# One attention sequence of 24 items, with the single-head layer as its guest

## The chip, the cores and the metric

The kernel runs on one core of a Trainium2 chip. The metric is the device time of one execution in microseconds (us). The five engines of the core are named as in the profile: PE is TensorE's matmul, PEld its weight loads, DVE is VectorE, ACT ScalarE, POOL GpSimd, SP SyncE, which here only issues transfers.

## What is computed

Four transformer layers work on `x` (8 batches of 56 tokens of 128 features), a long context `ctx` (8 x 1500 x 128) and a condition `cond` (8 x 128). Layer 0 is cross attention from `x` to `ctx` with 16 heads; layer 1 attends to `ctx` with a single head and mixes three experts; layers 2 and 3 each have self-attention of 16 heads, cross attention to `ctx` with 16 heads and a two-layer MLP. The reference, cut:

```python
# layer 0: 16 heads of 8, adaptive layer norm (scale, bias from silu(cond)) on x and on ctx
x = x + softmax(q @ k.T / sqrt(8)) @ v @ Wp + bp
# layer 1: one head of 128
nx = layer_norm(x) * gamma + beta
evidence = softmax((nx @ Wq) @ (ctx @ Wk).T / sqrt(128)) @ (ctx @ Wv)
combined = concat([nx, evidence, cond broadcast over the tokens])       # 384 features
router_probs = softmax(combined @ router_W + router_b)                  # 3 experts
h = silu(combined @ e_w1[e] + e_b1[e])                                  # 256 features, e = 0..2
routed = sum over e of router_probs[e] * (h[e] @ e_w2[e] + e_b2[e])
g = sigmoid(silu(combined @ gate_w1 + gate_b1) @ gate_w2 + gate_b2)
x = x + g * (routed @ out_w + out_b)
# layers 2 and 3 (six modulations from silu(cond) each)
x = x + gate_a * (self_attention(modulate(layer_norm(x))) @ W_proj + b_proj)
x = x + cross_attention(layer_norm(x), ctx) @ W_cproj + b_cproj
x = x + gate_m * (gelu(modulate(layer_norm(x)) @ W1 + b1) @ W2 + b2)
```

## The kernel before

The work is eight batches in each of three layers with a long cross attention of 16 heads (0, 2 and 3). One batch of one such layer is an *item*. The class `Attention` runs a list of items as a pipeline: in *period* p every engine works on three items. For item p it forms scores (PE step `S`, 12 chunks of 125 keys, into `score_ps`), takes exponentials (ACT step `E`, `prob_sb`) and sums over the values (PE step `PV`, into `oacc_ps`). For item p+1 it forms the scores once more only to take their maxima (PE steps `M0.0` to `M2.7`, DVE reduces each). For item p+2 it turns and projects the context into keys and values (PE `T`, `K`, `V`; where the layer normalizes its context, POOL first makes `hat_sb`; such an item is called *hat* in the code, layers 0 and 2 have it). The keys are split in three bf16 parts and sent by transfers to the rows of `kstack` that each head needs (18 per item, issued by SP, steps `s0.0` to `s2.2`). At the start of a period DVE copies the sums of the item before into `o_sb` (step `O`); their 24 copies mark the periods in the trace.

The order on each engine within a period is a written list (`template`, one for hat items and one for others). Into it *guests* are inserted: a `Half` is the dense work of four batches (224 columns) after one layer and before the next, as a sequence of named steps on each engine. The table `GUESTS` says, for each guest, engine and period, behind which step of the list each of its steps stands: `y:PV4` in `('pe', 8)` puts `y` behind `PV4` in PE's order of period 8. Engines execute their orders strictly in order and wait on semaphores. Results on PE go through a ring of three PSUM banks, `ring_ps`, shared by attention and guests; a step waits until the engine that takes the earlier content of its bank is done. `BANKS` writes out the bank of each step.

Before the change there are two such sequences. The first, `a0`, has the 8 items of layer 0 and no guest. Then a serial middle follows, at full width (448 columns, all eight batches): projection and layer norm, the class `Evidence` (layer 1's attention, four pairs of batches: scores for a pair of batches in `score_ps`, DVE takes the row maximum, ACT the exponential, PE transposes the probabilities and sums over the context), the experts (`Dense`), layer 2's self-attention (`Own`) and its queries. While it waits, PE issues products of the identity with a constant matrix (`keep_busy`), whose results nobody reads. The second sequence, `a1`, has 16 items (8 of layer 2, 8 of layer 3), with the four guests e2a, e2b (end of layer 2 and self-attention of layer 3, for batches 0 to 3 and 4 to 7) and e3a, e3b (end of layer 3). Products in f32 appear as two records each.

Of the kernel before, what the change touches and what calls it, by code (L numbers as in the profile page):

```python
# [73 lines left out]
MOD = {m[0]: n for n, m in enumerate(MODS)}  # L74

# [32 lines left out]
BUFFERS = 3  # L108
# [22 lines left out]
def wait_all(eng, *needs):  # L131
# [4 lines left out]
    for ticks, value in most.items():  # L136
# [8 lines left out]
OWN_PAD = 4 * OWN_ROWS * GW  # L145


GUESTS = {'e2a': {('act', 4): 'u0:E6 u1:E6 sq0:K2 u2:E8 u3:E8 sq1:E8 t0:E9 t1:E9 y:E11',
# [38 lines left out]
         ('dve', 15): 'e.xc:OTT e.sq:OTT e.vs:OTT e.xh:OTT e.scaled:OTT e.shifted:OTT',  # L187
         ('dve', 16): 'in0:OTT in1:OTT h0:OTT h1:OTT gated:OTT x:OTT',
         ('pe', 12): 'proj:M0.2',
         ('pe', 15): 'e.mean:S4 e.var:S7 e.rep:S10 u0:PV5',  # L190
# [2187 lines left out]
```

## Time and profile before

| | before |
|---|---|
| three runs | 888.56, 883.29, 888.12 us (median 888.12) |
| profiled execution | 883.98 us, span 882.2 us |
| PE busy | 795.9 us, 90% |
| DVE, ACT, POOL busy | 593.2 (67%), 503.2 (57%), 393.2 us (45%) |
| copies of an item's sums | first at 89.9 us, last at 857.0 us |
| layer 0's last full period ends | 213.6 us |
| first period of the second sequence starts | 467.0 us |

The span runs from the first to the last instruction; the profiled execution lies 1.8 us above its span. A share of busy time is a mean over stages that have different limits, so the stages are read one by one: the stretches below are cut at copies of an item's sums and at the borders of the middle.

### The profile page before, as it was taken

The numbers are of one execution on the slowest core, as the hardware profiler recorded it, in microseconds if no ns is written. First come the engines' busy times: TensorE is split into PE (matmuls) and PEld (weight loads), VectorE is DVE, ScalarE is ACT, GpSimd is POOL, SyncE is SP. The second block draws the span as 40 slices with busy tenths as digits, with TensorE's granted clock in tenths as the row PEclk, the third lists the DMA queues.
The fourth block names the chain that finished last, engine by engine and source line by source line (L and its number), as shares of the span: only waits on it lengthen the run. The fifth ranks groups of instructions, "written<-read, shape, count | busy, mean of one in ns | idle before, by whom it ended". The sixth has DMA issues, their size and how long they took to land.

```text
span 882.2 us, 23060 instructions
## 1 busy us (share of the span) xinstructions
PE 795.9 (90%) x9613; PEld 534.1 (61%) x9613; DVE 593.2 (67%) x1301; ACT 503.2 (57%) x786; POOL 393.2 (45%) x519
## 2 busy tenths in 40 slices
PE   6659999999989988687599999999999899999996
PEld 4336667777656634365167777767766676666763
DVE  7947877777623266454667777876778768777834
ACT  8337777776612220343077776666667656666663
POOL 7764766663000500752856666752335505333000
PEclk9689999999999999898689999999999999999999
DMA  8795545436935200440924454433452443543200
GB/s 213 195 232 124 139 112 141 133 91 199 316 118 161 65 20 1 142 108 15 223 63 130 126 141 125 122 89 108 135 162 83 130 131 89 156 130 97 57 3 10
DMA packets 82171, 106.71 MB, mean 121 GB/s; under 512 B 11502, under 2 KB 75758, under 8 KB 81812
## 3 DMA queue, kind: packets, MB, share of 16 engines
q1 hardware_dynamic: 81492, 104.62, 43.2%
q8 instruction: 76, 1.25, 0.6%
q10 hardware_dynamic: 576, 0.63, 0.3%
q14 instruction: 27, 0.22, 0.1%
HBM read 41.37 MB, written 0.23 MB: 47 GB/s over the span
## 4 chain that ended last, share of the span: by engine, by line
PE 72%; DVE 14%; POOL 6%; ACT 4%; issue 2%; DMA 2%; SPq 0%; DVEq 0%; POOLq 0%; ACTq 0%
PE ring_ps L589 14%; PE oacc_ps L614 14%; PE score_ps L603 12%; PE ring_ps L573 7%; PE ring_ps L566 6%; DVE max_sb L707 4%; PE ring_ps L559 3%; PE ring_ps L1644 2%; DMA kstack<-part_sb 2%; DVE tok L1411 1%; PE score_ps L1491 1%; PE ring_ps L579 1%; POOL hat_sb L773 1%; POOL kstack L2002 1%; ACT prob_sb L686 1%
## 5 line engine op out<-in xcount | busy, mean ns | idle before, releaser
L707 DVE TENSOR_REDUCE max_sb<-ring_ps 128x1 f32<-128x500 f32 x576 | 365.9, 672 | 104.0 <-PE ring_ps L589 101.6
L686 ACT ACTIVATE prob_sb<-score_ps 125x896 f32<-125x896 f32 x288 | 255.3, 921 | 85.3 <-PE score_ps L603 84.7
L589 PE MATMUL ring_ps<-kstack,qstack 128*128 128x500 bf16 x576 | 200.4, 391 | 25.9 <-DMA kstack<-part_sb 11.1
L782 POOL TENSOR_TENSOR key_sb<-key_sb,part_sb 128x500 f32<-128x500 f32 x72 | 82.0, 1140 | 189.5 <-ACT key_sb L668 188.9
L603 PEld LDWEIGHTS score_ps<-qstack,kstack 128*128 128x128 bf16 (+1 forms) x2304 | 139.2, 102 | 42.8 <-issue 11.7
L603 PE MATMUL score_ps<-qstack,kstack 128*128 128x112 bf16 (+1 forms) x2304 | 158.2, 215 | 3.1 <-ACT prob_sb L686 2.3
L614 PE MATMUL oacc_ps<-prob_sb,val_sb 125*32 125x168 f32 (+1 forms) x3456 | 139.5, 294 | 0.9 <-ACT prob_sb L686 0.6
L614 PEld LDWEIGHTS oacc_ps<-prob_sb,val_sb 125*32 125x32 f32 x3456 | 97.5, 109 | 49.0 <-issue 19.6
L589 PEld LDWEIGHTS ring_ps<-kstack,qstack 128*128 128x128 bf16 x576 | 51.1, 99 | 90.3 <-DVE max_sb L707 33.6
L787 POOL TENSOR_TENSOR part_sb<-key_sb,part_sb 128x500 bf16<-128x500 f32 x72 | 82.5, 1146 | 5.6
L773 POOL TENSOR_SCALAR hat_sb<-nat_sb,norm_now 125x128 f32<-125x128 f32 x184 | 81.4, 459 | 1.7
L668 ACT ACTIVATE part_sb<-ring_ps,vec_sb 128x500 bf16<-128x500 f32 x72 | 49.0, 680 | 23.7 <-PE ring_ps L566 23.0
L674 ACT COPY val_sb<-ring_ps 125x384 f32<-125x384 f32 x72 | 34.5, 479 | 48.4 <-PE ring_ps L573 48.4
L573 PE MATMUL ring_ps<-w_sb,ctxT_sb 128*125 128x128 f32 x384 | 53.6, 288 | 5.2 <-ACT key_sb L668 2.4
L573 PEld LDWEIGHTS ring_ps<-w_sb,ctxT_sb 128*125 128x125 f32 x384 | 49.6, 198 | 9.7 <-ACT key_sb L668 3.4
L566 PE MATMUL ring_ps<-ctxT_sb,w_sb 128*128 128x500 f32 x96 | 49.6, 608 | 1.2 <-DVE max_sb L707 0.7
L668 ACT ACTIVATE key_sb<-ring_ps,vec_sb 128x500 f32<-128x500 f32 x72 | 48.8, 678 | 0.0
L1688 POOL TENSOR_TENSOR tok_rstd<-tok_var,minus_half 112x4 f32<-112x4 f32 x4 | 4.1, 1034 | 99.7 <-DVE tok_var L1702 99.6
L785 POOL CAST part_sb<-key_sb 128x500 bf16<-128x500 f32 x72 | 43.4, 603 | 4.5
L688 ACT CAST qstack<-ring_ps 2x448 bf16<-2x448 f32 x24 | 12.5, 521 | 49.9 <-PE ring_ps L579 49.9
L559 PE MATMUL ring_ps<-ident,hat_sb 125*128 125x125 f32 x192 | 31.8, 296 | 7.8 <-POOL hat_sb L773 6.8
L759 POOL TENSOR_TENSOR norm_now<-norm_now,minus_half_keys 125x12 f32<-125x12 f32 x16 | 36.7, 2292 | 1.3
(301 smaller groups left out, 1003.2 us busy)
## 6 DMA issues: line engine op xcount, KB each, us to landing
kstack<-part_sb SPq DMA_DIRECT2D x432, 125.0 KB, 2.4
nat_sb<-ctx_nat SPq DMA_DIRECT2D x20, 672.0 KB
qstack<-qpart_sb SPq DMA_DIRECT2D x60, 112.0 KB, 2.3
nat_sb<-ctx_T SPq DMA_DIRECT2D x8, 750.0 KB, 4.4
w_sb<-ctx_nat SPq DMA_DIRECT2D x5, 672.0 KB
w_sb<-weights SPq DMA_DIRECT2D x1, 3268.5 KB, 13.5
kstack<-ctx_T SPq DMA_DIRECT2D x4, 750.0 KB, 13.7
nat_sb<-ctx_nat SPq DMA_DIRECT2D x20, 78.0 KB
```

The costliest lines, as they stand in the source:

```text
L559: last = pe.transpose(ps[:, c * CK:(c + 1) * CK], hat_sb[:, j * CJ + c, :], ident[0:CK, 0:CK])
L566: last = pe.matmul(ps[:, 0:KB], layer.wkey, self.context_T(i)[:, j * KB:(j + 1) * KB], start=True, stop=True)
L573: last = pe.matmul(ps[0:CK, c * D:(c + 1) * D], self.context_T(i)[:, k0:k0 + CK], layer.wval, start=True, stop=True)
L589: last = pe.matmul(ps[:, 0:KB], queries(p, n, D), kstack[:, u, p, j * KB:(j + 1) * KB], start=True, stop=True)
L603: last = pe.matmul(score_ps[0:window(c), c % 2, p // 4, at:at + 2 * LQ], kstack[:, u, p, c * CK:c * CK + window(c)], queries(p, n), start= ...
L614: return pe.matmul(oacc_ps[tile * GW:(tile + 1) * GW, at:at + nh * LQ], val_sb[0:CK, u, c, g * GW:(g + 1) * GW], prob_sb[0:CK, c % PROBS, ...
L668: return act.activation(dst, src, ACT.Identity, bias=layer.bkey)
L686: return act.activation(dst, score_ps[0:CK, c % 2, :, 0:HALF], ACT.Exp)
L707: return dve.tensor_reduce(max_sb[:, p, j:j + 1], ring_ps[:, self.bank[f"{i}.{name}"], 0:KB], AX.X, ALU.max)
L773: last = pool.tensor_scalar(hat_sb[:, c, :], nat_sb[0:CK, u, c, :], norm_now[:, 1, c:c + 1], norm_now[:, 0, c:c + 1], ALU.add, ALU.mult)
L782: return pool.tensor_tensor(rest, rest, part_sb[:, 0, cols], ALU.subtract)
L787: return pool.tensor_tensor(part_sb[:, 2, cols], rest, part_sb[:, 1, cols], ALU.subtract)
```

## The change

The two sequences become one of 24 items, and the serial middle goes. What it did is done by two new guests, e0a (batches 0 to 3, in periods 4 to 7) and e0b (batches 4 to 7, in periods 8 to 10), of the class `First`, which is a `Half` with another head: projection of layer 0, layer 1's attention and experts, then layer 2's self-attention. A small guest `pre` makes the modulations of layers 2 and 3 in period 0, the products of the condition with layer 1's weights in period 3, sends the second part of the weights in period 2 and clears buffers on POOL in period 0. The guests e2a to e3b move to periods 12 to 24 and get new places.

In `First` the two pairs of batches of a half overlap: the second pair's scores run while the first pair's softmax is under way. The context for layer 1 comes in 12 pieces per half (6 of `ctx` transposed, 500 keys of two batches each, for the scores; 6 as it lies, for the sums), two transfers of 256 KB each, through three buffers: two in `ev_in`, one in `tok`. A piece waits until PE has used the piece three places earlier; the first three of e0a are sent in period 0. PE forms the first two experts' products ahead of the router's. In every `Half` the split keys of the self-attention (six transfers) are now issued by ACT instead of SP, and ACT's copies `y` and `m.y` are dropped, DVE reading PSUM itself.

```diff
-        a0 = Attention("att0", [(layer0, n) for n in range(B)], EARLY_L0, {})
-        a1 = Attention("att1", [(l, n) for l in (layer2, layer3) for n in range(B)], EARLY_L2,
-                       {B: next_queries(halves[0]), B + HB: next_queries(halves[1])}, halves, BANKS)
+        before = Before(GUESTS.get("pre", {}))
+        e0a = First("e0a", 0, longs, "3", "L2", GUESTS.get("e0a", {}))
+        e0b = First("e0b", 1, longs, "7", "L2", GUESTS.get("e0b", {}), e0a)
+        guests = [before, e0a, e0b, e2a, e2b, e3a, e3b]
+        a0 = Attention("att", [(l, n) for l in (layer0, layer2, layer3) for n in range(B)], EARLY_L0,
+                       {B + HB * i: next_queries(g) for i, g in enumerate((e0a, e0b, e2a, e2b))}, guests, BANKS)
...
             for p in a0.periods(-2):
                 a0.run("pe", pe, p)
 
-            d = d1
...
-            d.product(pe, "proj", [(w("L0_Wp"), o_t)])
...
-            evi.tensor(pe, lambda eng: eng.wait_ge(d1.dve.sem, d1.dve.after("qk")), later_modulations)
...
-            for e in range(E_N):
-                keep_busy(pe, 0 if e else 12)
-                pe.wait_ge(d.dve.sem, d.dve.after(f"h{e}1"))
-                d.product(pe, f"o{e}", [(w("L1_e_w2", 2 * e + r), hidden[2 * e + r]) for r in range(2)])
...
-            for p in a1.periods():
-                a1.run("pe", pe, p)
...
+            def keys_sent(self, act, part):
+                act.wait_ge(*self.after("dve", f"k.{part}"))
...
+                stack_keys(act, half_kpart, part, own_keys[:, 0:PAIRS * HT].rearrange("r (p k) -> r p k", p=PAIRS),
+                           slice(0, HT), self.keys_in)
...
+            def evidence_scores(self, pe, k, j):
+                ps = self.ring(pe, f"s{k}{j}")
...
+                block, loaded = self.part(NJ * k + j)
+                pe.wait_ge(*loaded)
+                for t in range(2):
+                    at = (2 * k + t) * LQ
+                    last = pe.matmul(ps[64 * t:64 * t + 64, 0:KB], ev_q[:, at:at + 64], block[:, t, 0:KB], start=True, stop=True,
+                                     skip_group_check=True)
...
+            def scores_kept(self, act, k, j):
+                act.wait_ge(*self.after("dve", f"mx{k}{j}"))
+                return self.done("act", act.copy(ev_sc[k][:, j * KB:(j + 1) * KB], self.ps(f"s{k}{j}")[:, 0:KB]), f"c{k}{j}")
...
+            def head_sync(self, sp):
+                for index in range(12):
+                    block, (into, _) = self.part(index)
+                    if index >= EV_SLOTS:
+                        sp.wait_ge(*self.after("pe", self.taken_in(index - EV_SLOTS)))
...
+         ('pe', 4): 'proj:M0.2 e.mean:K0 e.var:M0.4 e.rep:K1 eq:PV1 eqk:S6 s00:M1.3 s01:M1.3 s02:M1.3 s10:M2.0 s11:PV3 '
+                    's12:PV3 pt00:PV3 pt01:PV3 u00:S9 pt02:S9 u01:M2.2 u02:M2.3 pt10:M2.3 pt11:M2.3 ut0:M2.3 u10:S11 '
+                    'pt12:S11 u11:S11 u12:M2.5 ut1:PV4 ev:V1 w0:MTa w1:MTa lA:MTa lB:MTa w2:MTa',
```

How the instructions move, at three places. First PE's order where layer 1's scores are formed. Before, in the middle, they stand alone: L1491 are the scores of a pair of batches, L1512 the transposes of the probabilities, L1527 the sums, L353 the products that keep PE busy, L2044 the modulations.

```order
L1491 MATMUL score_ps<-part_sb,tok 64x500
L2044 MATMUL score_ps<-cond_silu,w_sb 128x8 x12
L353 MATMUL ring_ps<-ident,mean_mat 128x512 x3
L1512 MATMUL ring_ps<-ident,key_sb 125x128 x12
L1491 MATMUL score_ps<-kstack,tok 64x500 x6
L1527 MATMUL oacc_ps<-nat_sb,hat_sb 64x128 x24
L353 MATMUL ring_ps<-ident,mean_mat 128x512 x2
L1512 MATMUL ring_ps<-ident,key_sb 125x128 x12
```

Of the change, the same work on PE in period 4 (e0a): L1560 are layer 1's scores, L1570 its transposes, L1582 its sums; L667 are the maxima's products of the attention, L681 its scores, L692 its sums.

```order
L644 MATMUL ring_ps<-ctxT_sb,w_sb 128x500
L667 MATMUL ring_ps<-kstack,qstack 128x500
L1560 MATMUL ring_ps<-ev_in,ev_q 64x500 x4
L1560 MATMUL ring_ps<-tok,ev_q 64x500 x2
L667 MATMUL ring_ps<-kstack,qstack 128x500
L692 MATMUL oacc_ps<-prob_sb,val_sb 32x168 x8
L692 MATMUL oacc_ps<-prob_sb,val_sb 32x112 x4
L667 MATMUL ring_ps<-kstack,qstack 128x500
L681 MATMUL score_ps<-qstack,kstack 128x112 x8
L667 MATMUL ring_ps<-kstack,qstack 128x500
```

The products that kept PE busy are gone, and between one block of layer 1's scores and its transposes stand steps of the attention. All of it now goes through the ring of three banks, where before the scores had `score_ps` and the sums `oacc_ps` to themselves.

Second, SP's order. Before, in a plain period, the 18 key parts of an item (L380) stand between the context's loads (L361, L362).

```order
L380 DMA kstack<-part_sb 16x8x500 x18
L361 DMA nat_sb<-ctx_nat 112x1536
L362 DMA nat_sb<-ctx_nat 13x1536
L380 DMA kstack<-part_sb 16x8x500 x18
L361 DMA nat_sb<-ctx_nat 112x1536
```

Of the change, SP in period 4: L457 are the key parts, L1801 and L1803 the pieces of context for layer 1.

```order
L457 DMA kstack<-part_sb 16x8x500 x6
L1801 DMA ev_in<-ctx_T 128x500 x4
L1801 DMA tok<-ctx_T 128x500 x2
L457 DMA kstack<-part_sb 16x8x500 x3
L1803 DMA ev_in<-ctx_nat 125x512 x4
L1803 DMA tok<-ctx_nat 125x512 x2
L457 DMA kstack<-part_sb 16x8x500 x3
L1803 DMA ev_in<-ctx_nat 125x512 x4
L1803 DMA tok<-ctx_nat 125x512 x2
L457 DMA kstack<-part_sb 16x8x500 x6
```

Eighteen transfers of layer 1 stand in three bundles of six between the eighteen key parts.

Third, ACT's order in period 5, where the six transfers of the self-attention's keys (L457, `w_sb<-tok`) now stand; before, six rows `L380 DMA w_sb<-w_sb 16x8x224` stood on SP. L764 are the attention's exponentials, L1233 the guest's query blocks, L752 and L753 the attention's values.

```order
L1233 COPY qpart_sb<-w_sb 64x4x56
L457 DMA w_sb<-tok 16x8x224 x3
L1233 COPY qpart_sb<-w_sb 64x4x56
L764 ACTIVATE prob_sb<-score_ps 125x896
L752 COPY val_sb<-ring_ps 125x4x4x24
L753 COPY val_sb<-ring_ps 125x4x2x16
L457 DMA w_sb<-tok 16x8x224 x3
L764 ACTIVATE prob_sb<-score_ps 125x896 x2
```

The transfers stand among the exponentials, so ACT issues them in its own order.

## Rows read from the trace of the kernel before

**Rows 1.** Stretches of the span: busy us and instructions by engine; clock, DMA share

```profile
core 0: us, PE busy (x) PEld busy (x) DVE busy (x) ACT busy (x) POOL busy (x), PEclk, DMA share, GB/s
...
213.60:249.00 35.40, 31.52 (x536) 22.39 (x535) 18.55 (x43) 22.22 (x28) 0.00 (x0) 1.00 0.89 298
249.00:302.00 53.00, 50.73 (x401) 32.74 (x400) 17.03 (x40) 12.85 (x20) 6.99 (x3) 0.94 0.37 103
302.00:344.00 42.00, 36.85 (x116) 16.77 (x115) 27.94 (x42) 6.07 (x11) 7.25 (x2) 0.96 0.15 37
344.00:426.00 82.00, 57.72 (x662) 38.10 (x661) 37.60 (x51) 26.02 (x47) 42.11 (x57) 0.87 0.31 86
426.00:467.00 41.00, 37.15 (x342) 20.53 (x341) 32.00 (x59) 17.76 (x27) 27.85 (x43) 0.79 0.57 142
467.00:540.20 73.20, 72.77 (x968) 51.81 (x967) 53.75 (x106) 54.07 (x85) 49.13 (x73) 1.00 0.48 129
540.20:634.70 94.50, 91.66 (x1343) 65.66 (x1343) 71.14 (x150) 63.83 (x112) 46.35 (x62) 1.00 0.40 111
...
658.20:752.10 93.90, 89.20 (x1320) 63.01 (x1319) 71.21 (x151) 60.59 (x106) 36.64 (x44) 1.00 0.40 113
752.10:822.50 70.40, 69.94 (x935) 47.81 (x934) 53.14 (x108) 48.24 (x76) 25.63 (x27) 1.00 0.47 130
```

**Rows 2.** PE's groups by line in 302 to 344 us: busy, mean, idle before

```profile
L353 PE MATMUL oacc_ps<-ident,mean_mat 128*128 128x512 bf16 x48 | 11.3, 379 | 0.0
```

**Rows 3.** Chain of waits from 249 us on: start us, us, what

```profile
265.58 2.69 PE score_ps L1491 x12
...
268.37 1.73 DVE s_max L1556
...
281.11 1.57 PE ring_ps L1512 x12
...
295.07 1.61 ACT key_sb L1539 x2
...
299.27 2.76 PE oacc_ps L1527 x47
...
317.90 2.96 DVE tok L2305
```

**Rows 4.** PE's groups by line in 249 to 302 us

```profile
L2044 PE MATMUL score_ps<-cond_silu,w_sb 128*128 128x8 f32 x24 | 2.8, 257 | 0.0
...
L2067 PE MATMUL score_ps<-cond_sb,w_sb 128*128 128x8 f32 x20 | 2.4, 252 | 0.0
```

**Rows 5.** PE's groups of the guest e2a in 540.2 to 634.7 us

```profile
L948 PE MATMUL ring_ps<-qstack,w_sb 128*128 128x112 bf16 x32 | 2.3, 214 | 0.0
L937 PE MATMUL ring_ps<-ident,tok_rstd 112*128 112x112 f32 x12 | 2.0, 293 | 0.0
...
L979 PE MATMUL ring_ps<-tok,w_sb 128*128 128x224 f32 x8 | 2.0, 370 | 0.1
...
L987 PE MATMUL ring_ps<-tok,w_sb 128*128 128x224 f32 x8 | 1.8, 366 | 0.0
L925 PE MATMUL ring_ps<-tok,mean_mat 128*128 128x224 f32 x6 | 1.8, 376 | 0.0
...
L930 PE MATMUL ring_ps<-mean_mat,tok 128*112 128x1 f32 x12 | 1.5, 232 | 0.1
...
L1020 PE MATMUL ring_ps<-ident,own_maxparts 128*64 128x128 f32 x1 | 0.3, 299 | 0.2 <-ACT val_sb L675 0.2
```

**Rows 6.** Issues on SP and ACT (start us, us); landings (KB, us)

```profile
122.98 17.27 SPq L380 DMA_DIRECT2D kstack<-part_sb  x18
...
1.65 0.45 ACTq L2142 DMA_DIRECT2D ident<-identity  x1
...
nat_sb<-ctx_T SPq DMA_DIRECT2D x8, 750.0 KB, 4.4
w_sb<-weights SPq DMA_DIRECT2D x1, 3268.5 KB, 13.5
```

More of the change, by code:

```diff
@@ L967, in tensor, with head_tensor @@
             def tensor(self, pe):
-                nm, h = self.nm, self.h
+                yield from self.head_tensor(pe)
+                if self.follow:
+                    yield from self.own_tensor(pe)
+            def head_tensor(self, pe):
+                nm = self.nm
                 ps = self.ring(pe, "proj")
@@ L1055, in split @@
+                yield self.done("dve", dve.tensor_tensor(xh, xc, self.ps(f"{s}.rep")[:, 0:HT], ALU.mult), f"{s}.xh")
+                if scale:
+                    dve.wait_ge(*self.after("dve", f"{s}.xh"))
+                    yield self.done("dve", dve.tensor_tensor(self.by_batch(xh), self.by_batch(xh), self.mod(shift), ALU.add),
+                                    f"{s}.shifted")
             def split(self, engine, eng, x, parts, whole, t):
@@ L1068, in vector, with head_vector @@
             def vector(self, dve):
-                nm, l, h = self.nm, self.layer, self.h
+                yield from self.head_vector(dve)
+                if self.follow:
+                    yield from self.own_vector(dve)
+            def head_vector(self, dve):
+                nm, l = self.nm, self.layer
                 dve.wait_ge(*self.after("pe", "proj"))
@@ L1142, in scalar, with head_scalar @@
             def scalar(self, act):
+                yield from self.head_scalar(act)
+                if self.follow:
+                    yield from self.own_scalar(act)
+            def head_scalar(self, act):
                 nm = self.nm
@@ L1167, in scalar @@
                                 "k")
-                for part, copy, name in self.blocks("act", act.copy, 1, ""):
-                    act.wait_ge(*self.part_made("q", part))
-                    yield self.done("act", copy(), name)
+                copies = self.blocks("act", act.copy, 1, "")
+                yield self.query_block(act, copies)
+                yield self.query_block(act, copies)
+                yield self.keys_sent(act, 0)
+                yield self.query_block(act, copies)
+                yield self.keys_sent(act, 1)
+                yield self.keys_sent(act, 2)
                 act.wait_ge(*self.after("pe", "val"))
-                act.wait_ge(own_pads_ready, 3)
+                act.wait_ge(*before.after("pool", "ones"))
                 for n in range(HB):
@@ L1242, in sync @@
                     return
+                yield from self.head_sync(sp)
                 def placed(part, into):
@@ L1623, in __init__ @@
                 self.dve = Ticks(sem(f"{tag}_dve_done"), values)
-                self.shared = "b00" in curves and "b01" not in curves
-                self.pool = Ticks(sem(f"{tag}_pool_done"), [v.replace(".vs", ".rs") for v in values if v.endswith(".vs")]
-                                  + ([f"b{part}1" for part in range(3)] if self.shared else []))
+                self.pool = Ticks(sem(f"{tag}_pool_done"), [v.replace(".vs", ".rs") for v in values if v.endswith(".vs")])
                 self.products = products
@@ L1719, in to_blocks @@
                     act.wait_ge(self.dve.sem, self.dve.after(f"q.{'012'[part]}"))
-                    for e in range(1 if self.shared else 2):
+                    for e in range(2):
                         half = slice(64 * e, 64 * e + 64)
@@ L1736, in modulate @@
                 self.step(dve, dve.tensor_tensor(by_batch(xh_t), by_batch(xh_t), mod(shift), ALU.add), f"{t}.shifted")
-            def gated(self, dve, y, gate, t):
-                self.step(dve, dve.tensor_tensor(by_batch(y), by_batch(y), mod(gate), ALU.mult), f"{t}.gated")
-                self.step(dve, dve.tensor_tensor(x_t, x_t, y, ALU.add), f"{t}.x")
         EARLY_L0 = {
@@ L1949, in _ @@
             sp.dma_start(x_t, x_T).then_inc(loaded_x, 16)
-            for g in halves:
+            for g in guests:
                 g.begin("sp", sp)
@@ L1990, in _ @@
         def _(pool):
-            for g in halves:
+            for g in guests:
                 g.begin("pool", pool)
@@ L2112, in _ @@
-            keep_busy(pe, 10)
-            pe.wait_ge(d.dve.sem, d.dve.after("a2"))
-            d.product(pe, "out", [(w("L1_out_w"), T(14))])
-            own_pe(d, pe, "L2", "x")
-            own2.tensor(pe, ready(d2, "own.k"), lambda i: a1.run("pe", pe, -2, only=lambda name: name[0] in ("T", "kK", "V")[i]),
-                        lambda i: pe.wait_ge(*a1.after("act", 0, ("T2", "K2", "V2")[i])), project("L2"))
-            d = d_mid["L2"]
-            keep_busy(pe, 2)
-            pe.wait_ge(d.dve.sem, d.dve.after("y"))
@@ L2130, in _ @@
-            a1.run("pe", pe, -1, only=lambda name: name[0] in "VM")
-            for p in a1.periods():
-                a1.run("pe", pe, p)
         @block.scalar
         def _(act):
-            for g in halves:
+            for g in guests:
                 g.begin("act", act)
@@ L2288, in _ @@
-            d = d2
-            dve.wait_ge(d.pe.sem, d.pe.after("ev"))
-            d.step(dve, dve.tensor_copy(ev_t, d.ps("ev")), "ev")
-            for e in range(E_N):
-                dve.wait_ge(d.pe.sem, d.pe.after(f"l{e}"))
-                d.step(dve, dve.tensor_tensor(by_batch(logit[e]), by_batch(d.ps(f"l{e}")), anchor(e), ALU.add), f"l{e}")
-            d.step(dve, dve.tensor_tensor(xc_t, logit[0], logit[1], ALU.max), "m01")
-            d.step(dve, dve.tensor_tensor(xc_t, xc_t, logit[2], ALU.max), "m")
@@ L2296, in _ @@
-            for e in range(E_N):
-                d.step(dve, dve.tensor_tensor(logit[e], logit[e], xc_t, ALU.subtract), f"d{e}")
-            dve.wait_ge(d.pe.sem, d.pe.after("g1"))
-            d.step(dve, dve.tensor_tensor(by_batch(T(8)), by_batch(d.ps("g1")), anchor(E_N), ALU.add), "gu")
-            dve.wait_ge(d.act.sem, d.act.after("gt"))
-            d.step(dve, dve.scalar_tensor_tensor(T(8), T(12), 1.0, T(8), ALU.add, ALU.mult), "gh")
-            dve.wait_ge(d.act.sem, d.act.after("p2"))
@@ L2303, in _ @@
-            d.step(dve, dve.tensor_tensor(xc_t, logit[0], logit[1], ALU.add), "s01")
-            d.step(dve, dve.tensor_tensor(xc_t, xc_t, logit[2], ALU.add), "s")
-            d.step(dve, dve.reciprocal(xc_t, xc_t), "r")
-            for e in range(E_N):
-                d.step(dve, dve.tensor_tensor(logit[e], logit[e], xc_t, ALU.mult), f"p{e}")
-            dve.wait_ge(d.act.sem, d.act.after("gt2"))
-            d.step(dve, dve.tensor_scalar(T(12), T(12), 1.0, None, ALU.add), "g")
-            for i, (e, r) in enumerate(H):
-                dve.wait_ge(d.pe.sem, d.pe.after(f"u{e}{r}"))
-                d.step(dve, dve.tensor_tensor(by_batch(hidden[i]), by_batch(d.ps(f"u{e}{r}")), anchor(E_N + 1 + i), ALU.add),
-                       f"u{e}{r}")
@@ L2331, in _ @@
-            d.gated(dve, T(8), "L2.gate_a", "y")
-            d.ln_dve(dve, "ln", 1e-6)
-            dve.wait_ge(d.pe.sem, d.pe.after("q"))
-            d.step(dve, dve.tensor_scalar(q_t, d.ps("q"), vec(nm["q_b"]), HD ** -0.5, ALU.add, ALU.mult), "q")
-            d.split(dve, q_t, [qsplit_sb[:, i, :] for i in range(3)], "q")
-            for p in a1.periods(-1):
-                a1.run("dve", dve, p)
 def kernel(**inputs):
```

1124 lines of the change are left out of this document (506 added, 618 removed), and 146 rows, old and new, of tables (EARLY_L2, GUESTS, HEAD, WEIGHTS).

## The prediction

> **What bounds the kernel now.** I read the table of stretches first [rows 1]. TensorE's columns are what counts: in 467 to 540.2 us (three periods of the second attention sequence, layer 2) it is busy 72.77 of 73.20 us, in 752.1 to 822.5 (three periods of layer 3 without a guest) 69.94 of 70.40. So inside a sequence a period takes 73.20/3 = 24.4 us (layers 0 and 2) or 70.40/3 = 23.47 us (layer 3), and TensorE sets it; VectorE works 53.75/3 = 17.9 us of such a period, ScalarE 18.0, GpSimd 16.4. Between the two sequences it is otherwise. From 213.6 to 249 the first sequence drains (no item follows, GpSimd does nothing), from 249 to 344 comes the single-head layer, from 344 to 426 the self-attention of layer 2 at full width, until 467 the second sequence fills. TensorE's busy time there contains work that computes nothing: in 302 to 344 the grouped rows have 48 products of the identity with the mean matrix, 11.3 us [rows 2], which no one reads. The chain of waits from 249 on shows why [rows 3]: scores 2.69 us, then VectorE's maximum 1.73, then ScalarE's exponential 1.61, then transposes 1.57, one behind the other; further on a reciprocal of 2.96 us on VectorE stands alone. The whole page has TensorE at 90%, but these 218 us are bound by latency, the rest by TensorE. The granted clock also falls below full speed there (0.79 in 426 to 467, a mixture of its two levels of 1.2 and 2.4 GHz) and is 1.00, the upper one, from 467 on.
>
> **What goes.** The two drain periods and the middle, 213.6 to 467.0, are 253.4 us. At 213.6 item 5's sums are copied, at 467.0 item 8's; in one sequence that is three periods: 253.4 − 3 × 24.4 = 180.2 us less. 882.2 − 180.2 = 702.0.
>
> **What is added once.** The 24 modulation products (2.8 us) move into period 0 and the 20 anchor products (2.4 us) into period 3 [rows 4], both between TensorE's own steps, so they count in full: 5.2, with a wait or two 5.5. At the end the first MLP half of layer 3 (e3a's `u0`, `u1`, eight records of the 224-column kind, 2.0 us by [rows 5]) now stands behind the last output, and ScalarE's copy `y` is gone from each of the two chains; I take +1. Sum 702.0 + 5.5 + 1 = 708.5. The 3268.5 KB of weights land 13.5 us after their issue [rows 6] in period 2, and their first user is the anchor step at the end of period 3; the key parts queued behind them on SyncE (18 issues take 17.27 us of a period, [rows 6]) come some 2 us ahead of their reader by my count. I take nothing; without that cover it is the 13.5 us once.
>
> **What is added per half.** The dense work of four batches becomes a guest of periods 4 to 7 (e0a) and 8 to 10 (e0b): it lies between the attention's instructions on each engine. Its price is TensorE's own time plus what waits it brings in. TensorE's time, from the nearest rows: a product of 224 columns is two records, about 0.47 us (0.45 to 0.5 by the groups x8 1.8 and x8 2.0, [rows 5]); there are 33 per half (1 projection, 1 mean, 3 for q, qk and ev, 20 experts/router/gate, 1 second gate, 6 second experts, 1 out), 15.5. One variance 1.5/3 = 0.5 and one replication 2.0/3 = 0.67. Scores 2.69 a pair of batches, transposes 1.57, sums 2.76 [rows 3], two pairs a half: 14.0. Two transposes back 0.5. Together 31.2. Then layer 2's self-attention, which halves of layers 2 and 3 already do as guests: the 18 rows of the guest in 540.2 to 634.7, from 2.3 down to 0.3 us [rows 5], add up to 22.1, its MLP head (x8 2.0, x8 1.8, a third of the means' 1.8, of the variances' 1.5 and of the replications' 2.0, a projection like any product 0.5) is 6.1, so 16.0 remain. A half costs 31.2 + 16.0 = 47.2 us by such rows.
>
> What waits come with it has two estimates. The two guests of before: e2a lengthens its three periods by 94.5 − 24.4 × 2 − 23.5 = 22.2 us, e2b by 93.9 − 70.4 = 23.5 [rows 1], together 45.7 for 2 × 22.1 = 44.2 by rows, a factor of 1.03: 49 us a half. By walking through the order: in period 4 three banks of the ring serve attention and evidence, and each of six score blocks holds its bank for VectorE's maximum and then ScalarE's copy (a third each of 1.73 and 1.61 us, which are for 1500 columns, [rows 3], so 1.1), about 2 us; in period 5 the softmax of the router, the reciprocal (2.96 at full width, about half here) and the experts' second products follow one another, with half of the 28 us VectorE worked on this in 302 to 344 [rows 1], about 3; where period 5 ends and the output's sums are due, 2; in period 6, 1. That is 8, so 55. I take 53, nearer the second, since e2's chain has no softmax and no evidence in it. 708.5 + 2 × 53 = 814.5 us of span; the profiled run of before took 883.98 for a span of 882.2, so **816 us** (the three runs of before have their median at 888.12, the profiled one lies near the lower end).
>
> **What I cost at nothing, and its cover.** The evidence's context comes in blocks of 500 columns through three slots: 24 transfers a half of 256 KB, which the order shows in three bundles of six (and six early) between the key parts on SyncE. SyncE spends 0.96 us on one key part (17.27/18), waits among it; 18 + 18 + 2 issues at that price are 36 us of a period of about 45. A 750 KB transfer lands in 4.4 us [rows 6], so a block, two transfers of 256 KB, takes at most 2 × 0.96 + 4.4 = 6.3 us; between the reading of one slot and its next use stand softmax and transposes of 5 us or more. If nothing covered them, nine blocks of 4 us (6.3 less what their issue overlaps) = 36 us a half. The six own-key transfers of a half now stand on ScalarE, 0.46 us an issue [rows 6], 2.8 us a half, in periods where ScalarE has a quarter of its time free [rows 1]; all on the chain it would be 4 × 2.8 = 11 us. For SyncE they no longer stand ahead of key parts, worth nothing while TensorE is at its limit. A rule of the Trainium skill ("DMA: Bandwidth & Descriptors", section Issuing engines are not separate DMA queues) says that another issuing engine saves only the issue time on the sequencer; by it this part is worth at most SyncE's issues, and the sum has none of it.
>
> **The rivals.** *A: another engine's order sets the guest periods.* ScalarE and VectorE execute in order; a copy that waits for evidence holds the attention's exponentials behind it, and those hold TensorE's sums. The single-head dense part of 302 to 344 took 42 us at full width, of which TensorE's real work is 36.85 − 11.3 = 25.6; if half of the 42 stays uncovered in each half, a half is up to 47 + 8 + 21 = 76, with a quarter 66, with less 60: X (what a half adds) lies between 60 and 75: 830 to 860, 845 in the middle. For it: VectorE has about 18 of 24.4 us per period and gets some 14 + 6 + the own attention's. Against: e2's factor 1.03. *B: the three slots bind.* 36 us a half uncovered: 816 + 72 = 888, no change. Against: the order puts each bundle well ahead of its reader. *C, on the other side: e0a's chain does not end in its periods.* Item 8's first maxima in period 7 need layer 2's queries, which end the chain. Periods 4 to 6 with the guest offer 3 × 24.4 + 53 = 126 us plus about 20 of the period after. The chain costs time one for one from about 145 us on; the old serial chain of 249 to 426 [rows 1] took 177 at full width. A half that took all of 177 would lose 32 each, 880; it gets over 1% slower than the median of before only from 185 on (816 + 2 × 40 = 896), for example with 60 handoffs between the two sequences of 1.5 us each in which a guest step waits its place: 126 + 90 = 216, lost 71 a half, 816 + 142 = 958. Against: at half width each pass is shorter, and e2's chain fits in its three periods. *D: TensorE has hidden slack.* Weight loads are 51.81 of 73.20 us [rows 1], 71%, and matmuls overlap; guest products could then slip into each other. With 7 us of slack in each of the six guest periods, 42 less: 774. Against: e2a's 22.1 us by rows did cost 22.2. (The Trainium skill, "Perfetto Trace Analysis", section Identifying the Most-Contended Engine, calls matmul busy share a poor measure of headroom and names weight-load busy share instead; by that rule D holds, and this trace's guests disagree.)
>
> **How the numbers follow.** Forecast 0.69 (797 to 832, X from 43 to 61), A 0.20, D 0.06, B 0.02, C 0.03. The range runs from the forecast's lower end to 852, which takes in two thirds of A; D, B, C and the rest of A, 0.06 + 0.02 + 0.03 + 0.07 = 0.18, are left out. Faster by over 1% (the size that a measurement here tells from none): forecast, A and D, 0.95; within 1%: B, 0.02; slower: C, 0.03.
>
> **What would show it.** Copies of the outputs in one series of 24; periods 4 to 6 and 8 to 10 together 3 × 24.4 + 53 = 126 us a half, TensorE above 90% busy in them; full clock throughout after the start; in periods 4 and 8 TensorE's idle time in front of evidence scores below 1 us and ended by VectorE or ScalarE, not by a transfer (B). A shows as TensorE below 85% there with waits ended by ScalarE or VectorE; C as a gap in front of the first maxima of period 7; D as guest periods below 115 us a half. The forecast is wrong if plain periods change from 24.4 or 23.5, if the clock drops inside the sequence, or if the tail grows by more than 3 us.

## The result, and the profile after

| | before | after |
|---|---|---|
| median | 885.7 us (4 runs) | 875.49 us (873.29 to 877.57, 4 runs) |
| ratio | | 0.9884 [0.9853, 0.9915] |
| profiled execution | 883.98 us, span 882.2 | 873.29 us, span 871.5 |
| PE busy | 795.9 us | 780.7 us |
| first copy of an item's sums | 89.9 us | 97.2 us |

The change makes the kernel 1.2% faster where 8% was forecast; the time lies 59 us above the forecast and outside its range. The sequence is there as described: 24 copies, and from period 2 on plain periods of 24.4 to 25.2 us (layers 0 and 2) and 23.1 to 23.4 (layer 3). What failed are the periods with a guest. The table of stretches of the kernel after (columns as in [rows 1]): periods 1 to 3, e0a's three, e0b's three, e2a's three together, e2b's three together, the tail.

```profile
core 0: us, PE busy (x) PEld busy (x) DVE busy (x) ACT busy (x) POOL busy (x), PEclk, DMA share, GB/s
...
97.20:175.60 78.40, 76.23 (x992) 54.47 (x991) 60.87 (x165) 55.53 (x85) 54.86 (x86) 1.00 0.60 173
175.60:237.70 62.10, 48.23 (x481) 32.34 (x480) 25.76 (x58) 28.08 (x45) 18.50 (x26) 0.89 0.49 143
237.70:283.10 45.40, 41.97 (x439) 31.46 (x439) 36.24 (x78) 25.58 (x46) 19.72 (x31) 1.00 0.28 74
283.10:321.60 38.50, 35.01 (x627) 24.95 (x627) 22.92 (x51) 22.87 (x41) 19.02 (x28) 0.96 0.29 77
...
346.80:407.80 61.00, 48.11 (x487) 32.06 (x487) 26.73 (x58) 28.42 (x47) 19.82 (x29) 0.92 0.47 143
407.80:455.60 47.80, 43.04 (x439) 31.81 (x438) 37.12 (x81) 24.77 (x47) 19.84 (x31) 1.00 0.37 100
455.60:496.40 40.80, 38.58 (x627) 29.43 (x626) 22.91 (x49) 23.05 (x40) 19.57 (x29) 0.83 0.26 72
...
520.80:620.00 99.20, 93.52 (x1343) 67.54 (x1342) 72.82 (x150) 63.18 (x110) 45.20 (x62) 0.98 0.39 108
...
643.10:739.90 96.80, 93.34 (x1319) 65.25 (x1319) 69.62 (x150) 60.19 (x104) 36.25 (x44) 0.96 0.39 108
...
844.30:871.50 27.20, 19.63 (x91) 12.77 (x91) 10.97 (x27) 7.30 (x16) 0.77 (x1) 0.94 0.03 8
```

e0a's three periods take 146.0 us and e0b's 149.6, where 126 each was forecast; in the first of each (periods 4 and 8) TensorE is idle for 14 and 13 us. e2a's periods take 99.2 (before 94.5), e2b's 96.8 (before 93.9) [rows 1]. Of the 57 us by which the span lies above the forecast (871.5 for 814.5), e0a has 20, e0b 23, e2a 5, e2b 3, the first copy 4.5 (97.2, where 89.9 and 2.8 for the modulations were counted) and the tail 1. And the granted clock is below 1.00 in seven of these rows, though before it stood at 1.00 from 467 us to the end. The whole-span chain of waits of the kernel after, of its longest pieces (start us, us, what) those of periods 4 and 8:

```profile
194.97 5.61 DMA tok<-ctx_T
202.10 11.82 DMA tok<-ctx_nat
215.49 14.71 DMA tok<-ctx_nat
...
375.08 12.43 DMA tok<-ctx_nat
...
389.95 11.56 DMA tok<-ctx_nat
```

The chain runs through transfers: the natural pieces of layer 1's context (`ctx_nat`, for the sums L1582) land 11.6 to 14.7 us after they were sent. The piece for the scores (`ctx_T`, same bytes) lands in 5.6. TensorE's waits for the natural pieces (engine line <- what ended it: us in total, times, longest) are 24.5 us together:

```profile
PE ring_ps L1582 <- DMA ev_in<-ctx_nat: 14.1, 7, 3.4
...
PE ring_ps L1582 <- DMA tok<-ctx_nat: 10.4, 4, 4.5
```

That is rival B's place, not its price or chance.

### The profile page after: what moved, and what is told of

Read it like the earlier page. It is cut to its first block, busy times and chain, and to the rows that moved or that the text cites. A ratio compares the mean times of both kernels' runs of the same rounds, so it can differ in the third digit from the quotient of the medians.

```text
span 871.5 us, 23503 instructions
## 1 busy us (share of the span) xinstructions
PE 780.7 (90%) x9735; PEld 548.0 (63%) x9735; DVE 580.4 (67%) x1344; ACT 514.1 (59%) x826; POOL 386.8 (44%) x540
## 4 chain that ended last, share of the span: by engine, by line
PE 74%; DMA 9%; DVE 6%; ACT 4%; POOL 4%; issue 2%; SPq 1%; POOLq 0%; ACTq 0%
PE oacc_ps L692 14%; PE ring_ps L667 14%; PE score_ps L681 12%; PE ring_ps L644 7%; PE ring_ps L651 7%; DMA tok<-ctx_nat 6%; DVE max_sb L785 3%; PE ring_ps L636 2%; PE ring_ps L1042 2%; PE ring_ps L1596 2%; DMA kstack<-part_sb 2%; PE ring_ps L657 1%; POOL kstack L2103 1%; ACT prob_sb L764 1%; PE ring_ps L1072 1%
## 5 line engine op out<-in xcount | busy, mean ns | idle before, releaser
L764 ACT ACTIVATE prob_sb<-score_ps 125x896 f32<-125x896 f32 x288 | 256.6, 922 | 93.8 <-PE score_ps L681 91.1
L667 PE MATMUL ring_ps<-kstack,qstack 128*128 128x500 bf16 x576 | 200.0, 386 | 18.5 <-DMA kstack<-part_sb 11.8
L681 PEld LDWEIGHTS score_ps<-qstack,kstack 128*128 128x128 bf16 (+1 forms) x2304 | 141.9, 103 | 39.6 <-issue 10.8
L681 PE MATMUL score_ps<-qstack,kstack 128*128 128x112 bf16 (+1 forms) x2304 | 160.3, 216 | 1.8 <-ACT prob_sb L764 1.0
L692 PE MATMUL oacc_ps<-prob_sb,val_sb 125*32 125x168 f32 (+1 forms) x3456 | 141.6, 297 | 0.5 <-ACT prob_sb L764 0.5
L692 PEld LDWEIGHTS oacc_ps<-prob_sb,val_sb 125*32 125x32 f32 x3456 | 98.4, 110 | 49.2 <-issue 21.9
L667 PEld LDWEIGHTS ring_ps<-kstack,qstack 128*128 128x128 bf16 x576 | 52.1, 99 | 79.5 <-issue 28.4
L752 ACT COPY val_sb<-ring_ps 125x384 f32<-125x384 f32 x72 | 34.5, 480 | 77.9 <-PE ring_ps L651 76.3
L636 PE MATMUL ring_ps<-ident,hat_sb 125*128 125x125 f32 x192 | 29.5, 279 | 2.4 <-DVE max_sb L785 0.6
L1329 POOL TENSOR_TENSOR tok_rstd<-tok_var,minus_half 112x2 f32<-112x2 f32 x6 | 4.5, 743 | 58.5 <-DVE tok_var L1130 58.5
```

The source lines that it names most:

```text
L636: last = pe.transpose(ps[:, c * CK:(c + 1) * CK], hat_sb[:, j * CJ + c, :], ident[0:CK, 0:CK])
L667: last = pe.matmul(ps[:, 0:KB], queries(p, n, D), kstack[:, u, p, j * KB:(j + 1) * KB], start=True, stop=True)
L681: last = pe.matmul(score_ps[0:window(c), c % 2, p // 4, at:at + 2 * LQ], kstack[:, u, p, c * CK:c * CK + window(c)], queries(p, n), start= ...
L692: return pe.matmul(oacc_ps[tile * GW:(tile + 1) * GW, at:at + nh * LQ], val_sb[0:CK, u, c, g * GW:(g + 1) * GW], prob_sb[0:CK, c % PROBS, ...
L764: return act.activation(dst, score_ps[0:CK, c % 2, :, 0:HALF], ACT.Exp)
```

## Experiments

Theory N was that the natural pieces are slow because of their shape: 125 rows a transfer. The other kinds in this kernel have 128 rows, or are split in 112 and 13 (`load_context`). Its rivals were the three slots (any landing is waited for) and contention for bytes. Each ratio below is to the kernel before, run on the same chip. Since the runs were spread over several chips, gains are taken as differences of ratios times 885 us.

### The natural pieces by 112 and 13 rows

```diff
...
-                            sp.dma_start(block[0:CK, t, :].rearrange("p (c k) -> p c k", c=4), ctx_nat[n][:, 4 * i:4 * i + 4, :])\
+                            rows = slice(0, NAT_SPLIT) if t == 0 else slice(NAT_SPLIT, CK)
+                            sp.dma_start(block[rows, :, :].rearrange("p t (c k) -> p t c k", c=4),
+                                         ctx_nat[n:n + 2, rows, 4 * i:4 * i + 4, :].rearrange("t p c k -> p t c k"))\
...
```

> Edit: a natural piece of layer 1's context (125 rows) is still sent in two transfers, but one takes rows 0 to 111 of both batches and the other rows 112 to 124, instead of 125 rows of one batch each; bytes, slots, order and waits stay. Theory N (a transfer of 125 rows is carried by few of the 16 DMA engines, so pieces land in 12 to 15 us): landings fall below 6 us, TensorE's waits for them in periods 4 and 8 nearly vanish, and with them the stretches at the lower clock; a half adds about 53 us instead of 73 and 76, so the time is about 832 us, ratio about 0.94 to the kernel before. Theory S (three slots: a piece is asked for only when its slot is read, any landing is waited for): about 5 us per wait less, some 860 us. Theory C (the bytes beside the key parts bind): no change, 875 us.

Measured 847.8 us, ratio 0.9561 [0.9525, 0.9598]: 28.6 us less than the change for the same bytes in as many transfers. The tables of stretches show why; the DMA share (last number but one) is the mean over 16 engines; it adds packet times by the stretch in which they start, so it can pass 1. In the kernel after, a stretch in which SyncE sends nothing but natural pieces:

```profile
208.50:212.50 4.00, 2.62 (x20) 2.32 (x21) 0.00 (x0) 1.12 (x2) 0.00 (x0) 0.69 0.33 123
```

In this kernel, such a stretch:

```profile
208.00:213.00 5.00, 4.83 (x56) 3.79 (x53) 1.34 (x4) 2.61 (x6) 0.00 (x0) 1.00 1.08 251
```

A share of 0.33 is about five engines of sixteen (0.31), at 123 GB/s; with 112 and 13 rows it is 1.08 at 251 GB/s. Contention for bytes is no explanation for the slow pieces: two thirds of the engines' time was free while they moved. In the chain of waits of period 4 (start us, us, what) the landings become

```profile
202.19 5.20 DMA ev_in<-ctx_nat
...
211.43 5.75 DMA tok<-ctx_nat
```

and TensorE is busy 45.3 of the period's 47.3 us. The Trainium skill ("DMA: Bandwidth & Descriptors", section Why a DMA increments its semaphore by 16 and not by 1) states that a transfer uses the largest number of engines, at most 16, that divides the slowest dimension of both its sides; by that rule it is 5 for 125 rows and 16 for 112. These traces agree (0.33 and 1.08). The pieces are still on the chain, but TensorE now waits little for them, as the prediction's cover had it for landings below 6.3 us. Theory N held for the transfers, but 832 us was not reached: e0a's periods still took 131.5 us and e0b's 136.2.

### The same with a quarter of the bytes

> Edit: as the first one (112 and 13 rows), and each natural piece sends only the last of its four chunks of 125 keys, a quarter of the bytes in as many transfers; the sums of layer 1 then use wrong context, which is the part of the computation that is left out. Theory N: no more than 3 us below the first edit's time, since transfers over all engines are hidden. Theory C or S: clearly below it, by 10 us or more, since bytes or landings are still waited for.

In the code that the edit before put in:

```diff
...
-                            sp.dma_start(block[rows, :, :].rearrange("p t (c k) -> p t c k", c=4),
-                                         ctx_nat[n:n + 2, rows, 4 * i:4 * i + 4, :].rearrange("t p c k -> p t c k"))\
+                            sp.dma_start(block[rows, :, :].rearrange("p t (c k) -> p t c k", c=4)[:, :, 3:4, :],
+                                         ctx_nat[n:n + 2, rows, 4 * i + 3:4 * i + 4, :].rearrange("t p c k -> p t c k"))\
...
```

Measured 845.1 us, ratio 0.9527 [0.9477, 0.9576]; the interval overlaps that of the full bytes. So the bytes of the natural pieces no longer set the time, and most of what remained above the forecast was not theirs. The slots and the pieces for the scores were not changed; TensorE's longest waits for the latter are 0.7 us in period 4 and 1.4 in period 8 of this kernel.

### The own keys back on SyncE

```diff
-                yield self.keys_sent(act, 0)
...
+                for part in range(3):
+                    self.keys_sent(sp, part)
+                    yield f"k{part}"
```

> Edit: only the six own-key transfers of a half go back from ScalarE to SyncE, behind the query transfers; all else as in the change. Theory: neither queue ends the time here, 875 us within 3. Rival: ScalarE's issues (about 0.5 us each) lie on the chain of the guest periods, up to 11 us faster. Other rival: SyncE's order holds the key parts up, slower by 5 us or more.

> Edit: both of the two edits before together (transfers of 112 and 13 rows, own keys sent by SyncE). If the keys' queue costs nothing where the evidence transfers no longer bind, as the transfers alone, about 832 us within 3; if ScalarE's issues matter once nothing else waits, up to 11 us less than that; if SyncE's order matters, more than that.

Measured 884.6 us on the change as it is (0.9987 [0.9951, 1.0023]) and 854.4 with the transfers of 112 and 13 rows (0.9644 [0.9583, 0.9704]): 9.1 and 7.3 us slower than with the keys on ScalarE. My value of nothing was wrong. TensorE's waits of the second of the two show the place:

```profile
PE ring_ps L1088 <- DMA w_sb<-tok: 8.1, 3, 4.2
```

The own maxima wait for the keys, which on SyncE stand behind the six query transfers; those take it 3.79 us to issue in period 5. Periods 5 and 9 are 4.8 and 4.9 us longer than with the keys on ScalarE. This was tried at one place in SyncE's order only, so the gain holds against that place.

### Where the clock falls: the shift transfer

With the transfers mended, the granted clock still stood at half for a stretch of period 10. The row of TensorE's timeline ahead of it (kernel with 112 and 13 rows; in brackets the idle time before and what ended it):

```profile
430.99 0.75 PE L1028 MATMUL ring_ps<-qstack,w_sb 128*128 128x112 bf16 x12 [2.40 <-DMA qstack<-own_shift]
```

and the stretch behind it in the same kernel's table:

```profile
431.00:445.00 14.00, 13.51 (x315) 11.66 (x316) 2.94 (x5) 5.25 (x10) 1.58 (x1) 0.52 0.01 2
```

TensorE is idle for 2.40 us, then works at a clock of 0.52, nearly all at 1.2 GHz, for 14 us. Two kernels tell the wait from the clock: one sends the shift earlier, one leaves it where it is and fills the wait.

```diff
-         ('sp', 9): 'w3:s0.0 q0:s2.1 q1:s2.1 q2:s2.1',
-         ('sp', 10): 'shift:load m0:s2.0 m1:s2.1 m2:s2.1'},
+         ('sp', 9): 'w3:s0.0 q0:s2.1 q1:s2.1 q2:s2.1 shift:s2.2',
+         ('sp', 10): 'm0:s2.0 m1:s2.1 m2:s2.1'},
```

> Edit, on top of the transfers of 112 and 13 rows (847.8 us): SyncE sends e0b's shift at the end of period 9 instead of the start of period 10. Before it TensorE waits 2.4 us for this transfer, and the clock then stands at its lower level from about 431 to 445 us. Theory K (short idle stretches in the guests are paid twice, by a stretch at the lower clock behind them): the wait and that stretch go, 2.4 + 13.65 / 2 = 9 us, about 839 us. Rival (the lower clock there has another cause): only the wait goes, about 845 us.

```diff
                     if n == 0 and i == 0:
+                        if self.tag == "e0b":
+                            keep_busy(pe, 8, ps)
                         pe.wait_ge(self.shift_in, 16)
```

> Edit, on top of the transfers of 112 and 13 rows: before e0b's first own scores TensorE does 8 products that nobody reads (about 2.5 us) while it waits for the shift transfer; the transfer itself stays where it is. Theory K: the wait stays, but the clock stays at its upper level behind it, about 6 us less, 842 us. Rival (the fall has another cause): 848 us or a little more.

Measured 841.4 us (0.9514 [0.9458, 0.9571]) and 840.0 us (0.9493 [0.944, 0.9546]). By the ratios they are 4.2 and 6.0 us below the kernel with 112 and 13 rows; their intervals overlap its own, so the whole time alone does not tell the two theories apart. The period does. The same place in the filled kernel's timeline (L430 the filling):

```profile
428.75 1.90 PE L430 MATMUL ring_ps<-ident,mean_mat 128*128 128x512 bf16 x8
430.49 0.75 PE L1030 MATMUL ring_ps<-qstack,w_sb 128*128 128x112 bf16 x12
```

and in its table of stretches:

```profile
427.00:438.00 11.00, 10.23 (x322) 7.82 (x322) 3.75 (x11) 5.61 (x12) 1.58 (x1) 1.00 0.18 51
438.00:449.00 11.00, 10.63 (x102) 7.42 (x101) 7.53 (x17) 7.46 (x11) 4.33 (x5) 1.00 0.24 62
```

The clock stays at 1.00, and the period (between two copies of sums) goes from 41.6 to 35.9 us; with the earlier shift it is 33.9. So in that period a wait of 2.4 us cost 7.7, more than half of it afterwards. The fall does not follow every such wait, though. In the kernel with the old places (next section), whose order on TensorE is the same up to here, TensorE waited 1.67 us for this transfer; the clock stayed at 1.00 and the period took 35.5 us:

```profile
PE ring_ps L1016 <- DMA qstack<-own_shift: 1.7, 1, 1.7
...
426.90:462.40 35.50, 32.93 (x626) 24.49 (x626) 22.91 (x48) 22.96 (x40) 19.50 (x29) 1.00 0.28 74
```

### Code, places, or idle: the own sums

The same kind of fall stands amid or behind the own self-attention's sums in e0a, e2a and e2b. In them TensorE runs 256 products of 56 x 56, and there its timeline has gaps that no event ends ("issue"). TensorE's waits in these sums with 112 and 13 rows (us in total, times, longest):

```profile
PE ring_ps L1042 <- issue: 5.5, 4, 2.1
...
PE ring_ps L1042 <- ACT w_sb L1295: 1.3, 4, 0.4
```

In the kernel before, the only waits of the same sums were

```profile
PE ring_ps L962 <- ACT w_sb L1183: 0.9, 2, 0.4
```

Two kernels asked what these gaps hang on: one shifts TensorE's code by 128 instructions (the 256 further waits below are 128 more in the trace), one gives e2a and e2b their old places.

```diff
-            pe.wait_ge(consts_ready, CONSTS)
+            for _ in range(257):
+                pe.wait_ge(consts_ready, CONSTS)
```

> Edit, on top of the transfers of 112 and 13 rows: 128 more instructions that only wait for a semaphore long since reached, at the head of TensorE's program, so that the rest of its program lies 8 KB further on; nothing else. Theory I (the gaps of 1.9, 2.1 and 0.9 us amid the 256 small products of the own attention, which no event ends, are TensorE waiting for its next piece of code): these gaps change by over 1 us each in either direction, and the stretches at the lower clock behind them come or go, so the time moves by up to 10 us. Rival: the gaps keep place and size within 0.3 us, and the time stays at 848 within 3.

> Edit, on top of the transfers of 112 and 13 rows: the guests e2a and e2b get the places and banks that they had before the change (periods counted 8 higher; ScalarE still sends the keys). They lengthened their periods by 22.2 and 23.5 us before and by about 31 and 27 now. Theory P (the new places cost it): back to 94.5 and 94 us of three periods each, 11 us less, about 837 us. Theory K with I: about as long as with the new places wherever the same gaps and the lower clock come, 848 us within 4.

The shifted code ran in 849.7 us (0.9597 [0.9535, 0.966]); its first copy came 6 us later, so by the medians the rest was some 4 us shorter, which is within the noise. The gaps shrank to 2.5 us in 3. But the kernel with the earlier shift has the same program on TensorE as the one with 112 and 13 rows, and its gaps were 3.7 us, not 5.5: the gaps change by 1.8 us without any change of the code. Theory I is not settled by this run; that the gaps are waits for code was argued (the 16 KB instruction transfers lie beside them), not shown.

The old places took 846.2 us (0.9580 [0.9527, 0.9633]). In its table of stretches e2a's periods take 101.1 us and e2b's 100.2, not 94.5 and 93.9:

```profile
486.80:587.90 101.10, 93.51 (x1344) 67.03 (x1344) 71.77 (x151) 63.18 (x110) 46.21 (x62) 0.98 0.38 104
611.60:711.80 100.20, 92.90 (x1320) 65.23 (x1319) 72.85 (x151) 59.58 (x104) 35.96 (x44) 0.97 0.37 105
```

Theory P falls: with the places of before the same guests cost 6.6 and 6.3 us more than before, against 7.7 and 3.0 with the new ones, and the clock is below 1.00 in them. The clock is not all of it: the stretches at half speed in them last 3.4 and 6.8 us, of which at most half is lost, and there are waits that the same places did not have before, three of them of 1.2 us.

What remained was to prevent the fall itself, by unread products in the own stage of every guest.

```diff
                     ps = self.ring(pe, f"sc{n}{i}")
+                    keep_busy(pe, 1, ps)
                     if n == 0 and i == 0:
```

> Edit, on top of the earlier shift (841.4 us): one product of 128 x 512 that nobody reads ahead of each of the 8 own-score steps of every guest, 8 x 0.21 = 1.7 us of TensorE's time a guest, 6.8 us in all; the own sums (256 small products) behind them stay. Theory K with I (gaps of 1 to 2 us amid the own sums, in which TensorE waits for its code, make the clock fall behind them): the gaps shrink, since code is used up more slowly, and the stretches at the lower clock behind the own stages of e0a, e2a and e2b (6.8 us each, 3.4 us lost each) go; net 6.8 - 10 - the gaps' 3 = about 835 us. Rival (the fall there has another cause, such as the small products themselves): the stretches stay, about 848 us.

> As the one before with two such products ahead of each own-score step, 13.6 us in all. Theory K with I: no stretch at the lower clock left behind any own stage, but no more to win, about 841 us. Rival: the stretches stay, 855 us.

Measured 831.2 us (0.9414 [0.9383, 0.9446]) with one and 836.8 (0.9488 [0.9433, 0.9543]) with two products. With one, 8.9 us were won although some 1.7 us of products were added to each guest. The waits of TensorE in the own sums, with one product:

```profile
PE ring_ps L1043 <- issue: 1.1, 2, 0.8
```

with two:

```profile
PE ring_ps L1043 <- issue: 0.2, 1, 0.2
```

And the stretch behind e2a's own sums, in the kernel with 112 and 13 rows:

```profile
566.50:572.00 5.50, 5.38 (x31) 4.21 (x27) 2.65 (x5) 1.56 (x3) 0.00 (x0) 0.53 0.00 0
```

and with one product:

```profile
555.60:562.00 6.40, 6.40 (x51) 4.36 (x52) 5.05 (x12) 3.67 (x7) 1.21 (x2) 1.00 0.01 3
```

The stretch that ran at 0.53 runs at 1.00, with the 256 small products still ahead of it, and in the profiled executions with one and with two products no fall is left in or behind any own stage. That the gaps are the cause is not shown by this: the filling changes the gaps and what TensorE does between them at once. And in other runs gaps and falls did not go together. With the earlier shift alone, the clock fell amid e0a's own sums, though in the 10 us ahead no wait of TensorE was longer than 0.24 us:

```profile
278.76:285.60 6.84, 6.63 (x161) 4.85 (x150) 2.28 (x5) 1.05 (x2) 2.08 (x2) 0.50 0.12 30
```

### The modulations, and all together

In the kernel after TensorE waited 6.24 us for key parts in period 0, and did the modulations behind them at the lower clock. Moved to the head of the period, on TensorE and VectorE, they fill the wait.

```diff
- 'pre': {('dve', 0): 'mods:M0.1 scales:M1.4 gates:M1.5 twice:M1.5',
+ 'pre': {('dve', 0): 'mods:- scales:M1.4 gates:M1.5 twice:M1.5',
...
-         ('pe', 0): 'mods:S1',
+         ('pe', 0): 'mods:-',
```

> Edit, on top of the earlier shift (841.4 us): the modulations stand at the head of period 0, where TensorE waits 4.3 us for key parts, instead of behind its second score step, where they ran at the lower clock for 5.25 us. If TensorE's time at that place was what the move of the modulations cost, the first copy of an item's sums comes some 5 us earlier, about 836 us. Rival (the waits for key parts in front move by as much): 841 us.

Measured 835.0 us, ratio 0.9463 [0.94, 0.9525]; the runs spread widely (829.8 to 841.7) and the interval overlaps that of the earlier shift alone, but the first copy came at 91.2 us (94.6 with the earlier shift alone, 97.2 after). TensorE's timeline in the kernel after:

```profile
64.52 0.60 PE L667 MATMUL ring_ps<-kstack,qstack 128*128 128x500 bf16 x1 [6.24 <-DMA kstack<-part_sb]
...
66.82 5.24 PE L1408 MATMUL ring_ps<-cond_silu,w_sb 128*128 128x8 f32 x24
```

and with all edits:

```profile
57.76 2.85 PE L1397 MATMUL ring_ps<-cond_silu,w_sb 128*128 128x8 f32 x24
```

The same 24 products take 5.24 us behind a wait and 2.85 ahead of it (2.8 before, [rows 4]).

> All the edits that won together: transfers of 112 and 13 rows, the earlier shift, one unread product ahead of each own-score step, the modulations at the head of period 0. If the gains add (831.2 with the first three, and the modulations 5.5 us earlier at the first copy of an item's sums), about 825 us, ratio about 0.935. If the waits for key parts at the start or the clock take it back, 831 us.

Measured 828.0 us (825.9 to 832.4), ratio 0.9348 [0.9311, 0.9385]: 5.4 points better than the change alone, and the fastest of these kernels. Against the same kernel without the move of the modulations (831.2) that gave 5.8 us by the ratios, whose intervals just touch, and 3.2 by the medians; the first copy came at 90.2 us, for 96.7.

## Why the prediction was wrong, point by point

**What goes** (180.2 us) and **the plain periods** came about as said: from period 2 on a plain period measures 24.4 to 25.2 us, and 23.1 to 23.4 in layer 3. The weights in period 2 cost nothing (24.6 us, 24.5 before); period 3 with the anchors' 2.4 took 27.8 (24.3 before).

**The step that failed first is the cover of the evidence's transfers.** "A block takes at most 6.3 us" came from the landing of a 750 KB transfer of 128 rows [rows 6]. The natural pieces have 125 rows, run over a third of the engines and took 11.6 to 14.7 us. The order had shown the shape (`125x512`), and the loads of the context right beside it stood there as 112 and 13 rows (`112x1536`); I compared bytes and not rows. With landings of 5.2 to 5.8 us in period 4 the cover held: TensorE is idle 2.0 us of it. Rival B was thus the mechanism, with a chance of 0.02, and its price of 36 us a half was too high: the split brought 28.6 us in all. The sign that I named for it looked at the wrong place: in front of the scores TensorE's waits stayed below 1 us, and the transfers were waited for in front of the sums.

**The second is a term that the sum did not have: the clock.** I said full speed throughout after the start, since it was 1.00 from 467 us on before. In the kernel after, each of four waits of 1.0 to 1.8 us in the guests' own stages or just behind them was followed by a stretch at half speed; what brings such a fall stays open, since it also came without such a wait, and once stayed away behind one. Sending the shift earlier brought 4.2 us (by itself not clear of the noise), one unread product per own-score step 8.9 more, and taking the modulations from behind a wait and the lower clock 5.8. These 2.8 us of products had been counted at full speed; they took 5.24. With the transfers' 28.6 that is 47.5 of the 59 us.

**The own keys on ScalarE** were put at nothing and are worth 7.3 to 9.1 us against the place on SyncE that was tried, the one gain that the sum did not have. The prediction's rule of the Trainium skill ("DMA: Bandwidth & Descriptors", section Issuing engines are not separate DMA queues), that another issuing engine saves only time on the sequencer, is not contradicted: what was saved is the keys' place behind the query transfers, whose issues take SyncE 3.79 us. I had put no price on who waits there.

**What a half adds, X = 53, came about right only with all the edits;** in the change as it is X is 73 and 76. With all edits e0a takes 131.4 us and e0b 131.2; the rows:

```profile
168.60:300.00 131.40, 123.35 (x1557) 88.11 (x1556) 84.91 (x184) 76.77 (x131) 57.28 (x85) 0.98 0.44 116
325.30:456.50 131.20, 121.79 (x1555) 86.41 (x1554) 86.59 (x183) 76.14 (x132) 59.15 (x89) 1.00 0.47 125
```

That is X = 58, of it 1.7 filling, and TensorE is idle 8.0 and 9.4 us of each, against the 8 of the walk through the order. Of the 13 us of span that remain over the forecast (827.8 for 814.5), these are 5 and 5, e2a with 98.8 us for 94.5 is 4, the tail with 27.2 for 26.2 is 1; the first copy takes 2.5 off (90.2 for 92.7).

**Rival A** had TensorE below 85% busy with waits ended by VectorE or ScalarE. Periods 4 and 8 are at 78% and 79%, but the waits were ended by transfers. **Rival C** did not occur: in the kernel after the period behind e0a takes 25.2 us. **Rival D** did not occur either; no guest was cheaper than its rows.

## What to carry to other kernels

Bound a new transfer by a row of the same shape, rows and engines, not of the same bytes; a partition count such as 125 beside a load that is split in 112 and 13 is the sign to look for. Where dense serial work is hidden between the steps of a pipeline, each wait that it brings is counted with what TensorE does right behind it, since a wait of 2.4 us cost its period 7.7 here; filling that wait with products that nobody reads gave back 5.7, and removing it 7.7. When hidden work costs more than its rows, take its transfers away first, then its waits one by one.

## What the runs showed of the hardware

The gaps amid the 256 small products of the own stage have no releaser in the profile, come and go between executions (5.5 and 3.7 us in total with one and the same program on TensorE) and shrink to 1.1 and 0.2 us when products of 512 columns stand between the groups. What the gaps wait for stays open. The clock went to half behind idle stretches of 1.0 to 2.4 us in this stage in most runs, but not behind one of 1.67 us, and in three kernels it fell with nothing longer than 0.24 or 0.43 us ahead of it; it stayed at full speed in e2a and e2b before the change, where the longest gap was 0.4 us, and in all four own stages with the filling, where it was 0.8. What decides it stays open as well.
